# A recommender tower on one core: the order of row transposes, activations and second-layer products at the end of the run

### What is the reference?

```python
out = gelu(_ln(amp @ post_W.T + post_b, post_g, post_be))      # z, 1024 x 512
...
h = jnp.concatenate([z, r_x], axis=1)                          # 1024 x 2560
h = jnp.maximum(h @ W_top1 + b_top1, 0.0)                      # 512 columns: first top layer
h = jnp.maximum(h @ W_top2 + b_top2, 0.0)                      # 256 columns: second top layer
y = h @ W_top3                                                 # 1 column: third top layer
```

### What was edited?

On PE, the transposes of rows 4 and 5 move ahead of `top_2(0)`, and those of rows 6 and 7 stay behind it. On ACT, the Gelu evacuations of rows 4 and 5 move ahead of `relu_2(0)`. In both calls of `top_2` the products of the last block (k = 3) of both column blocks are computed last, and only they wait for the fourth Relu of the first layer. The number of instructions of each kind is the same.

```diff
             for t in range(BT, T):
                 row_root(t)
+            row_gelu(4)
+            row_gelu(5)
             relu_2(0)
-            for t in range(BT, T):
-                row_gelu(t)
+            row_gelu(6)
+            row_gelu(7)
             result(0)
...
             def top_2(hf):
                 pe.wait_ge(fin_in["top2"], 16)
-                pe.wait_ge(t1_relu, (hf + 1) * KD)
                 if hf == 0:
 
                     pe.wait_ge(row_in, T)
+                pe.wait_ge(t1_relu, hf * KD + KD - 1)
                 for c in range(2):
-                    for k in range(KD):
-                        last = pe.matmul(ps[:, 4 + c, :], top2_wt[:, k, c * P:c * P + P], h1_T[:, k, :],
-                                         start=(k == 0), stop=(k == KD - 1))
-                    last.then_inc(t2_mm, 1)
+                    for k in range(KD - 1):
+                        pe.matmul(ps[:, 4 + c, :], top2_wt[:, k, c * P:c * P + P], h1_T[:, k, :], start=(k == 0), stop=False)
+                pe.wait_ge(t1_relu, hf * KD + KD)
+                for c in range(2):
+                    pe.matmul(ps[:, 4 + c, :], top2_wt[:, KD - 1, c * P:c * P + P], h1_T[:, KD - 1, :],
+                              start=False, stop=True).then_inc(t2_mm, 1)
...
             top_1(0)
             for t in range(BT, T):
                 post(t)
+            turn_row(4)
+            turn_row(5)
             top_2(0)
-            for t in range(BT, T):
-                turn_row(t)
+            turn_row(6)
+            turn_row(7)
             top_3(0)
```

### What did one profiled run look like?

The page is one execution under the profiler, slowest core; times in us unless marked ns, Lnnn a source line. Parts: engine busy times, 40 slices in busy tenths (PEclk is TensorE's granted clock), DMA queues, the critical chain, the costliest instruction groups (busy, mean ns, idle before and its releaser), DMA issues.

```text
span 2958.0 us, 34918 instructions
## 1 busy us (share of the span) xinstructions
PE 2913.3 (98%) x12862; PEld 2240.0 (76%) x12862; DVE 1258.6 (43%) x1716; ACT 1265.2 (43%) x1661; POOL 993.0 (34%) x502
## 2 busy tenths in 40 slices
PE   9999999999999999999999999999999999999998
PEld 7887888878888788887888888878889864444453
DVE  3131000320012300114017888885455337999972
ACT  2132121232212312123238878873434347988732
POOL 4434444455444344444642112124333440000010
PEclk9999999999999999999999999999999999999999
DMA  5333333344333333333531101113464477878620
GB/s 180 99 100 121 118 116 99 101 146 146 117 101 102 114 118 121 101 102 109 176 121 41 46 28 37 48 64 115 166 218 142 142 260 271 303 277 303 225 79 0
DMA packets 179220, 389.83 MB, mean 132 GB/s; under 512 B 12721, under 2 KB 105649, under 8 KB 168498
## 3 DMA queue, kind: packets, MB, share of 16 engines
q1 hardware_dynamic: 138978, 362.08, 36.5%
q10 hardware_dynamic: 39120, 26.38, 2.9%
q0 software_dynamic: 1024, 0.07, 0.1%
HBM read 327.13 MB, written 61.35 MB: 131 GB/s over the span
## 4 chain that ended last, share of the span: by engine, by line
PE 84%; DVE 9%; ACT 4%; issue 3%; POOL 0%; DVEq 0%; ACTq 0%; POOLq 0%
PE ps L344 25%; PE ps L345 25%; PE ps L346 25%; PE ps L1804 2%; DVE pp L1422 2%; PE ps L1877 1%; PE ps L1996 1%; DVE hT_hi L1164 1%; PE ps L1910 1%; PE ps L1969 1%; DVE hT_lo L1166 1%; PE ps L1956 1%; DVE pp L1426 1%; PE ps L1868 1%; PE ps L1939 1%
## 5 line engine op out<-in xcount | busy, mean ns | idle before, releaser
L1047 POOL TENSOR_TENSOR w_lo<-raw,w_hi 128x1024 fp32r<-128x1024 f32 x272 | 655.0, 2408 | 834.5 <-ACT w_hi L605 721.7
L605 ACT ACTIVATE w_hi<-raw 128x1024 fp32r<-128x1024 f32 x224 | 237.5, 1060 | 928.6 <-PE ps L346 924.3
L344 PE MATMUL ps<-hT_hi,w_lo 128*128 128x512 f32 x1024 | 404.4, 395 | 9.2 <-DVE hT_lo L1166 5.3
L344 PE MATMUL ps<-w_hi,x_lo 128*128 128x512 f32 x1024 | 399.1, 390 | 2.7 <-POOL w_lo L1047 2.7
L346 PE MATMUL ps<-w_hi,x_hi 128*128 128x512 f32 x1024 | 399.0, 390 | 0.0
L345 PE MATMUL ps<-w_lo,x_hi 128*128 128x512 f32 x1024 | 398.9, 390 | 0.0
L346 PE MATMUL ps<-hT_hi,w_hi 128*128 128x512 f32 x1024 | 398.7, 389 | 0.0
L345 PE MATMUL ps<-hT_lo,w_hi 128*128 128x512 f32 x1024 | 398.5, 389 | 0.0
L1224 DVE TENSOR_SCALAR stage<-ps,colt 128x512 f32<-128x512 f32 x64 | 48.1, 751 | 607.3 <-PE ps L346 596.9
L1191 DVE TENSOR_TENSOR h<-ps,b1row 128x512 f32<-128x512 f32 x64 | 39.8, 684 | 618.3 <-PE ps L346 618.3
L344 PEld LDWEIGHTS ps<-hT_hi,w_lo 128*128 128x128 f32 x1024 | 192.3, 188 | 54.5 <-DVE hT_lo L1166 12.6
(11 more groups left out here) (205 smaller groups left out, 5280.8 us busy)
## 6 DMA issues: line engine op xcount, KB each, us to landing
raw<-in_w_units SPq DMA_DIRECT2D x272, 512.0 KB, 3.5
int_b<-int_c SPq DMA_DIRECT2D x38, 1024.0 KB, 5.9
raw<-s_T SPq DMA_DIRECT2D x64, 512.0 KB, 4.1
at_t<-at_T SPq DMA_DIRECT2D x32, 768.0 KB, 6.9
int_b<-in_int_w SPq DMA_DIRECT2D x19, 1024.0 KB, 5.6
s_T<-stage ACTq DMA_DIRECT2D x64, 256.0 KB, 2.3
at_T<-out_st SPq DMA_DIRECT2D x64, 256.0 KB, 4.7
int_a<-int_c SPq DMA_DIRECT2D x14, 1024.0 KB, 6.3
```

What stands on the lines that cost most here:

```text
L344: pe.matmul(out, ll, rh, start=start, stop=False)
L605: act.activation(w_hi[u_slot(u, static)][:, :], raw[static % RAW][:, :], ACT.Identity).then_inc(hi_done, 1)
L1047: pool.tensor_tensor(lo, raw[slot][:, :].rearrange("p (k b) -> p k b", k=2) if len(lo.shape) == 3 else raw[slot][:, :], hi.bitcast(F32), A ...
```

### How fast was the old version?

| what | value |
|---|---|
| time, median of three runs (lowest, highest) | 2959.8 us (2959.64, 2962.56) |
| the profiled execution's own time, and its span | 2959.81 us, 2958.0 us |
| PE busy over the span | 98% |
| ACT busy, DVE busy over the span | 43%, 43% |
| last `post` matmul starts | 2911.7 us |
| DVE's bias addition for row 7 (`row_in` reaches 8) ends | 2913.02 us |
| normalisation of rows 4 and 5 ends on DVE | 2907.95 us, 2908.60 us |
| ACT's last row square root starts, and takes | 2914.19 us, 0.20 us |
| ACT's second Relu of `top_2(0)` starts, and takes | 2920.31 us, 0.69 us |
| whole kernel: the groups of matmuls above 1% of the chain that ended last | L344, L345, L346 with 25% each, L1804 with 2% |

### What was expected?

The prediction took the run's end as a one-core chain in which PE works and, where it stops, waits for ACT. Gains of 4.06 + 0.93 + 1.79 = 6.8 us from 2959.8 gave 2953.0; it predicted 2953.1 us, 2951.9 to 2954.8.

### Faster or slower?

About level: a run takes 0.28% less time than it did.

The kernel with the change takes 2952.64 us (median of ten runs, 2950.38 to 2953.6), against 2960.45 us for the kernel before (ten runs, 2959.63 to 2962.56). The ratio is 0.9972, with a 95% interval of 0.9964 to 0.998: faster by 5.9 to 10.7 us, 7.8 us by the medians.

The account below looks back on a forecast made before the run.

Parts of the forecast that it names:

- The wait for ACT: First half, between second and third layer: table load and Gelus of rows 4 and 5 move earlier, third layer starts 4.06 us earlier.
- No second table load: Rows 6 and 7 start without a load; if Relu behind Gelu cost a load each way, about 2954.5 us.
- The transposes of rows 4 and 5 cost nothing: Eight transposes (about 1.0 us) fill PE's 0.88 us wait ahead of the first half's second layer, which starts as before.
- The clock: First half's third layer takes 1.88 us instead of 2.81 with the wait gone: 0.93 us; if the clock falls anyway, 2953.9.
- The order of products: Second half's second layer: six of eight products need only blocks 0 to 2, so it starts 1.79 us earlier.
- The feared loss: Low clock moves to the second half's first layer, 28 us instead of 13.97, giving about 2967 us; chance of slower 0.02.

### Why the prediction came out as it did

The forecast was 2953.1 us, 6.7 us below the 2959.8 us of the kernel before; the measured median is 2952.64 us, and the ratio 0.9972 (0.9964 to 0.998). The time came out nearer (0.5 us off) than the gain (7.8 us by the medians, 1.1 us off), since ten runs put the kernel before at 2960.45 us: that part of the match is luck. The main cause of the gain is that ScalarE's table load and the Gelus of rows 4 and 5 left the chain that held TensorE between the first half's second and third layers. That alone starts the third layer 4.2 us sooner. With the clock that it keeps up it is worth 5.15 us, counted like the terms below from the start of the first half's first layer to the end of the run: with the moves of rows alone the kernel took 2954.46 us, against 2960.77 before. The rest is the second half's second layer, in which six of the eight products no longer wait for the fourth Relu.

- **The wait for ACT: 4.06 us forecast, 4.27 measured** (third layer 42.10 us behind the start of the first top layer before, 37.83 after). It has two pieces. With only the table load moved, by a Gelu of one column ahead of the Relus, the layer started 1.43 us sooner; the eight Gelus are the remaining 2.8. The forecast was 0.2 us short mostly since it let the first Gelu of row 6 start at the end of the Relu. In the trace the Gelus behind it start 0.10 us before the Relu's end (2918.50 against 2917.91 + 0.69), and the Relu itself came 0.05 us sooner.
- **No second table load: right.** ACT goes from Gelu to Relu and back with no load between them, in the kernel after as in the end of the kernel before. The page "ScalarE: Activation LUTs" of the Trainium skill, section "Table sets: the hidden batching unit", says that cheap functions such as relu and identity are part of every set; the trace agrees, with one load of 1.28 us for 16 Gelus and two Relus.
- **The transposes of rows 4 and 5 cost nothing: right.** They took 1.04 us of PE where it had waited 0.88 us for DVE's bias addition (the prediction opened with PE waiting for ACT wherever it stops, and this wait was for DVE), and the second layer started 28.46 us behind the first layer's start, against 28.51 before.
- **The clock: 0.93 us forecast, 0.93 measured, but it is not a constant.** The third layer took 2.81 us before and 1.88 after. With PE's wait filled by spare matmuls and nothing else changed, the layer started at the same place and took 1.88 us, so the slow layer came from the clock that fell after PE's wait. With the order of products changed alone, that same layer took 3.40 us, as the clock fell later and covered nearly all of it: how much work meets the low clock differs between these two profiles. The 0.93 us match because the forecast took the 2.81 us from the very profile that it is compared with.
- **The order of products: 1.79 us forecast, 1.79 measured** (15.60 to 13.81 us from the second half's first layer to its second). The gain is larger than the idle time of 1.63 us in the profile, as a matmul that needs not wait starts one pitch of 0.43 us behind the last and not behind its end (0.59 us). The first of the two blocks is now ready for ACT 6.21 us behind the layer's start instead of 3.71; that cost nothing, as the third layer waits for the second block.
- **The feared loss did not come.** The low clock did not move to the first layer of the second half, which took 13.97 us in both kernels, and the clock around the third layer was 1.00.

The terms as measured add up to 4.27 + 0.93 + 1.79 = 6.99 us, with 0.06 us in smaller pieces the 7.05 us of the stretch. The medians differ by 7.8 us. The 0.8 us between them lies well inside the interval of the ratio. It may be chance in the part of the run that the change leaves alone, where the two profiled runs differ by 2.35 us, or a low clock that on average cost the kernel before more than the 0.93 us of its one profile. With the moves of rows alone the gain is 6.3 us by the medians and 5.15 by the stretch, and from there to the whole change it is 1.8 and 1.90 us; so the excess stands with the step that keeps the clock up, which fits the second, but it lies within the noise. No run here tells the two apart.

### What carries over to other kernels?

When one engine waits for another at a late point of a chain, list what the waited-for engine does there that needs nothing from the last step: here a table load and half of the activations, worth 4.2 us once moved in front of the step that they didn't depend on. The load alone could be moved by one Gelu of a single column whose output nobody uses: 0.39 us of ACT's idle time for 1.43 us of PE's wait, and 2.35 us of the run with the clock. In a sum over a shared dimension, put the terms whose inputs come last at the end of all the sums and wait only there. For effects of a few microseconds in three milliseconds, measure from the last common instruction to the end, and not by the spans alone.

### What did the hardware show beside it?

TensorE's clock decided the length of two stretches whose own instructions the change leaves as they were. In the kernel before and in the one with only the products reordered, PE waited 2.81 us for ACT and then ran only eight short transposes with waits of 0.77 us and less between and behind them. The granted clock in the 4 us around the third layer was 0.67 and 0.61 (the upper level is 2.4 GHz, the lower 1.2 GHz), and that layer's four matmul instructions took 2.81 and 3.40 us instead of 1.88. In the kernel after, with the moves of rows alone and with the table load alone moved, the longest wait there was 1.39 us, and with spare matmuls in the wait it was 0.77 us: in all four the clock around the layer stayed at 1.00. Adding work to an idle engine made the run's last stretch 0.97 us shorter.

At the start of the run, the time until the clock is up differs from profile to profile: from 10 to 14 us it was 0.57 in the kernel before and 1.00 in the kernel after, which have the same instructions there. By 212 us the faster start was 1.9 us ahead; 0.33 us of that was an earlier first matmul (9.36 us against 9.69). The page "TensorE: Matmul & The Clock Gate" of the Trainium skill, section "What's actually happening", calls the number of slow matmuls at the start variable from run to run; these two profiles agree, though they are of two kernels, with 12 and 19 matmuls from 10 to 14 us.
